# A state-space and mixture-of-experts block: the experts image by image, the first image's router inside the scan stage

**Trace summary.** The page is one execution under the profiler, slowest core; times in us unless marked ns, Lnnn a source line. Parts: engine busy times, 40 slices in busy tenths (PEclk is TensorE's granted clock), DMA queues, the critical chain, the costliest instruction groups (busy, mean ns, idle before and its releaser), DMA issues.

```text
span 1094.0 us, 8789 instructions
## 1 busy us (share of the span) xinstructions
PE 863.2 (79%) x2435; PEld 404.6 (37%) x2435; DVE 922.0 (84%) x846; ACT 596.7 (55%) x970; POOL 872.1 (80%) x323
## 2 busy tenths in 40 slices
PE   5748988998898798889988988898897765007992
PEld 4213333433343243333333433333333334007992
DVE  6179999999999999999999999999999954605774
ACT  1455757674766667566756574766654333103551
POOL 3069999999999999999999999999999900372441
PEclk9779999999999999999998999999898886557997
DMA  3334346565565655565653535353653400011224
GB/s 86 149 163 192 132 186 189 194 182 205 158 228 166 216 201 166 192 168 195 185 192 146 202 118 215 113 212 155 234 191 117 135 1 1 22 53 52 64 65 129
DMA packets 58051, 163.31 MB, mean 149 GB/s; under 512 B 6548, under 2 KB 36644, under 8 KB 41620
## 3 DMA queue, kind: packets, MB, share of 16 engines
q1 hardware_dynamic: 55076, 158.03, 42.2%
q0 software_dynamic: 2272, 4.67, 1.3%
q10 hardware_dynamic: 656, 0.07, 0.0%
HBM read 147.00 MB, written 15.75 MB: 149 GB/s over the span
## 4 chain that ended last, share of the span: by engine, by line
DVE 33%; POOL 23%; PE 18%; issue 17%; ACT 5%; DMA 2%; DVEq 1%; SPq 0%; POOLq 0%; ACTq 0%
DVE ring L767 21%; POOL ring L437 11%; DVE ring L752 7%; PE y_ps L1097 6%; PE work L1047 3%; POOL dt L414 3%; POOL slot_rows L482 3%; POOL u L417 3%; POOL ring L428 3%; PE da_ps L1192 2%; PE y_ps L1200 2%; ACT da_ps L595 1%; ACT L542 1%; PE da_ps L995 1%; ACT L546 1%
## 5 line engine op out<-in xcount | busy, mean ns | idle before, releaser
L437 POOL TENSOR_TENSOR ring<-ring,c_rep 128x2048 f32<-128x2048 f32 x127 | 572.4, 4528 | 28.4 <-DVE ring L767 28.3
L767 DVE TENSOR_TENSOR_SCAN ring<-da_ps,ring 128x1024 f32<-128x1024 f32 x256 | 570.5, 2269 | 5.3 <-ACT da_ps L595 5.3
L1097 PE MATMUL y_ps<-ring,ident 128*128 128x512 f32 x1024 | 486.6, 622 | 72.1 <-POOL ring L437 72.0
L595 ACT ACTIVATE da_ps<-dt,decay 128x512 f32<-128x512 f32 x512 | 330.0, 681 | 166.4 <-DVE ring L767 165.8
L1097 PEld LDWEIGHTS y_ps<-ring,ident 128*128 128x128 f32 x1024 | 197.1, 198 | 352.4 <-issue 231.8
L752 DVE TENSOR_TENSOR ring<-u_ps,b_rep 128x2048 f32<-128x2048 f32 x96 | 217.6, 2267 | 28.3 <-ACT u_ps L572 14.8
L428 POOL TENSOR_TENSOR ring<-u,b_rep 128x2048 f32<-128x2048 f32 x32 | 145.2, 4538 | 0.0
L1047 PE MATMUL work<-xpad,w_conv 128*128 128x512 f32 x256 | 127.1, 642 | 22.3 <-ACT xi L532 20.9
L677 ACT ACTIVATE ring<-da_ps,ring 128x128 f32<-128x128 f32 x156 | 44.5, 368 | 77.9 <-PE da_ps L1192 74.6
L1047 PEld LDWEIGHTS work<-xpad,w_conv 128*128 128x128 f32 x256 | 50.8, 204 | 94.9 <-issue 63.2
L488 POOL DMA_INDIRECT y_rows<-ring,idx_i x39 | 37.7, 967 | 54.5 <-DVE ring L968 54.0
(11 more groups left out here) (190 smaller groups left out, 660.3 us busy)
## 6 DMA issues: line engine op xcount, KB each, us to landing
b_rep<-bc_rows SPq DMA_DIRECT2D x64, 1024.0 KB, 4.7
c_rep<-bc_rows SPq DMA_DIRECT2D x64, 1024.0 KB, 4.8
slot_rows<-pad_row SPq DMA_DIRECT2D x8, 1096.5 KB, 11.6
ring<-slot_rows SPq DMA_DIRECT2D x39, 64.5 KB, 1.8
xpad<-in_L_ffn_W_dram SPq DMA_DIRECT2D x1, 2048.0 KB, 11.4
c_rep<-y_rows SPq DMA_DIRECT2D x8, 256.0 KB, 4.8
bc_rows<-xdbl SPq DMA_DIRECT2D x16, 64.0 KB, 1.9
out_dram<-b_rep SPq DMA_DIRECT2D x4, 256.0 KB, 2.5
```

The costliest lines, as they stand in the source:

```text
L437: pool.tensor_tensor(ring[:, step % RING, :], ring[:, step % RING, :], c_rep[:, g, :], ALU.mult).then_inc(cmul_done, 1)
L595: act.activation(da_ps[:, CH * (2 * p + i):CH * (2 * p + i) + CH], dt[:, n % 2, d, :], ACT.Exp, scale=decay[:, place(n)[0], d, s:s + 1]).t ...
L767: dve.tensor_tensor_scan(h, a, h, 0.0, ALU.mult, ALU.add).then_inc(scan_done, 1)
L1097: ins = pe.matmul(y_ps[d][:, :], ident[:, :], ring[:, step % RING, CH * i:CH * i + CH], start=False, stop=(SG * g + i == S - 1))
```

**Old kernel.**

| what | value |
|---|---|
| time of the profiled execution | 1,096.03 us, span 1,094.0 us |
| busy share: PE, VectorE, ScalarE, GpSimd | 79%, 84%, 55%, 80% |
| 500 to 820 us (scan stage): PE, VectorE, ScalarE, GpSimd busy | 286.41, 309.48, 202.36, 311.94 us of 320 |
| 870 to 930 us: PE, VectorE, ScalarE, GpSimd busy | 37.67, 31.62, 20.26, 6.70 us of 60 |
| 930 to 970 us: the same | 1.45, 17.06, 3.67, 19.70 us of 40 |
| 970 to 1040 us: the same | 48.91, 33.86, 25.89, 31.78 us of 70 |
| 1040 to 1075 us: the same | 33.90, 22.81, 18.57, 15.87 us of 35 |
| 1075 to 1094 us: the same | 0.00, 8.87, 0.00, 1.52 us of 19 |
| granted PE clock at 910-930, 930-970, 970-1040, 1040-1075 us | 0.59, 0.50, 0.82, 1.00 of full speed |

**Task.**

```python
x = x + L0_conv(gn(x))                 # four selective scans: rows and columns, forward and back
t = tokens(x)                          # (2, 1024, 128)
t = t + attend(ln(t))                  # scan over the IMAGES: image 1 mixes in image 0
t = t + moe(ln(t))

def attend(H):                         # running softmax over axis 0 (2 steps)
    e = tanh(H @ fc_w.T + fc_b) @ score_w
    # out[0] = H[0];  out[1] = softmax(e[0], e[1]) . (H[0], H[1])

def moe(x):                            # 8 experts, top 2, hidden size 512
    logits = x @ Wr + br
    top_p, top_idx = top_k(softmax(logits), 2)
    weights = top_p / top_p.sum(-1)
    xn = (x - mean) * rsqrt(var + 1e-5)
    h = gelu((xn * ln_g[e] + ln_b[e]) @ W1[e] + b1[e])     # for each expert e
    y = h @ W2[e] + b2[e]
    return sum of weights * y of the two chosen experts
```

**Change tried.** Image 0 and image 1 are sorted and run apart. Image 0's residual add, both normalisations, router, choice, sort and scatters are put between steps of units 12 to 15 of the scan stage; VectorE makes every input product from step 116 on. A slot table is dense for each image: 23 tiles of 128 slots instead of a span for each expert, 46 tiles in all instead of 39. An expert's W1, W2, b1, b2 and normalisation columns are put together in a DRAM table (`w_tab`, 1,158 columns of float32 on 128 rows for each expert) during units 1 to 3, and SyncE loads one expert's part for each tile into one of six buffers; VectorE's copies of weights are gone. Image 1's normalisations, the attention and its router stand between tiles of image 0's experts. The choice is made from the logits by two rounds of maximum, and the weights by a tanh of the logits' difference. Square roots are made by Newton steps. Small operations of the choice and the numbering keep one operand in PSUM.

```diff
+ALL_DVE = 8 * 14 + 4
-TILES = (2 * T + NE * (P - 1)) // P
+SPAN = P * HT                                 # HT = 8 token tiles of an image
+GT = (2 * SPAN + NE * (P - 1)) // P           # 23
+TILES = NI * GT                               # 46
 def by_dve(step):
-    return step % 4 != 3
+    return step % 4 != 3 or step >= ALL_DVE
@@ SyncE
-            sp.wait_ge(tiles_known, 2)
-            sp.wait_ge(s_scatter, 16 * 2 * NT)
-            for k in range(TILES):
-                at = sp.value_load(tab_i[0:1, 1, k:k + 1], min_val=0, max_val=SLOT_ROWS - P)
+            def load_weights(k, expert):
+                sp.dma_start(w_at[k % WR], w_tab[bass.ds(expert, 1), :, :].rearrange("a p c -> (a p) c")
+                             ).then_inc(s_w_at[k % WR], 16)
+            for k in range(TILES):
+                g, i = k // GT, k % GT
+                if i == 0:
+                    sp.wait_ge(tiles_known[g], 1)
+                expert = sp.value_load(tab_i[0:1, g, i:i + 1], min_val=0, max_val=NE - 1)
+                wait(sp, y_ready, k - WR + 1)
+                if k < WR:
+                    load_weights(k, expert)
+                if i == 0:
+                    sp.wait_ge(s_scatter[g], 16 * 2 * HT)
+                if k >= WR:
+                    load_weights(k, expert)
                 wait(sp, x_turned, k - 3)
                 wait(sp, dest_read, k - 3)
-                sp.dma_start(xs[:, k % 4, :], slots[bass.ds(at, P), :]).then_inc(s_xs[k % 4], 16)
+                sp.dma_start(xs[:, k % 4, :], slots[g][P * i:P * i + P, :]).then_inc(s_xs[k % 4], 16)
+                if k == GT + 6:
...
+                    results_back(0, GT)
@@ GpSimd
+                if step == 8 * 13 + 3:
+                    first_norm()
+                if step == 8 * 13 + 5:
+                    second_norm()
+                if step == 8 * 14 + 7:
+                    scatter_ready(0)
+                if 8 * 14 + 7 <= step < 8 * 15 + 7:
+                    for i in range(2):
+                        scatter(0, 2 * (step - 8 * 14 - 7) + i)
             for k in range(TILES):
+                if k == SCATTER_AT:                       # 19
+                    scatter_ready(1)
+                    for i in range(2 * HT):
+                        scatter(1, i)
                 pool.wait_ge(dest_read, k + 1)
                 pool.wait_ge(y_ready, k + 1)
@@ VectorE, scan stage
+                    if (n, j) == (13, 0):
+                        add_x(0, 0, y_ps[0][:, :], t_turned, 1, t_made[0])
+                    if (n, j) == (13, 2):
+                        add_x(0, 1, y_ps[0][:, :], t_turned, 2, t_made[0])
+                        stats(0, range(HT))
+                    if (n, j) == (14, 4):
...
+                        choose(0, y_ps[1])
+                    if (n, j) == (14, 7):
+                        dve.wait_ge(counted, 1)
+                        number(0, work)
@@ VectorE, loop over tiles
-                dve.tensor_copy(w1_at[:, k % 3, :], w1_sb[:, expert[k], :]).then_inc(w_ready, 1)
-                dve.tensor_copy(w2_at[:, k % 3, :], w2_sb[:, expert[k], :]).then_inc(w_ready, 1)
+                if k == 1:
+                    add_x(1, 0, work[:, :], fill, FILL["t", 1, 0], emptied)
+                    stats(1, range(4))
...
+                if k == 14:
+                    dve.wait_ge(mixed, HT)
+                    stats(1, range(HT))
+                    second_norm(1, small[1]["mv"][:, :, 1])
...
+                if k == 20:
+                    dve.wait_ge(filled5, 6)
+                    choose(1, bank[5])
+                    gap(1)
+                    dve.wait_ge(filled5, 7)
+                    number(1, bank[5])
@@ PE, loop over tiles
+                if k in (2, 3):
+                    turn7(k - 2, four(h_of[0], 4 * (k - 2)))
+                if k in (4, 5):
+                    fc7(k - 2, 0, k - 4)
...
+                if k == 18:
+                    pe.wait_ge(emptied5, 5)
+                    pe.wait_ge(emptied7, 7)
+                    logits(bank[5], xnT[1]).then_inc(filled5, 1)
+                if k == 19:
+                    pe.wait_ge(chosen_known[1], 1)
+                    slot_counts(bank[5]).then_inc(filled5, 1)
                 if k + 1 < TILES:
                     expand(k + 1)
                 reduce(k)
```

More of the change, by code:

```diff
@@ L110, in build @@
     bc_dram = nc.dram_tensor("bc_rows", (2, 2 * S, CH), F32).ap()
-    slots = nc.dram_tensor("slot_rows", (SLOT_ROWS, WROW), F32).ap()
-    y_rows = nc.dram_tensor("y_rows", (2 * T + 4 * P, C), F32).ap()
+    slots = [nc.dram_tensor(f"slot_rows{g}", (SLOT_ROWS, WROW), F32).ap() for g in range(NI)]
+    y_rows = nc.dram_tensor("y_rows", (2 * T + YR * P, C), F32).ap()
+    w_tab = nc.dram_tensor("w_tab", (NE, P, WT), F32).ap()
     with ExitStack() as ctx:
@@ new lines, in build @@
+        counted = sem("counted")
+        slots_known = [sem(f"slots_known{g}") for g in range(NI)]
+        tiles_known = [sem(f"tiles_known{g}") for g in range(NI)]
+        s_scatter = [sem(f"s_scatter{g}") for g in range(NI)]
+        gap_known, weighed = [sem(f"gap_known{g}") for g in range(NI)], [sem(f"weighed{g}") for g in range(NI)]
+        h_made = [sem(f"h_made{g}") for g in range(NI)]
+        shift_made = sem("shift_made")
+        filled5, emptied5, filled7, emptied7 = sem("filled5"), sem("emptied5"), sem("filled7"), sem("emptied7")
@@ L185, in build @@
+        s_y = [sem(f"s_y{i}") for i in range(YR)]
+        s_back = [sem(f"s_back{g}") for g in range(2 * NI)]
+        x_turned, x_ready, dest_read = sem("x_turned"), sem("x_ready"), sem("dest_read")
         y_ready, final = sem("y_ready"), sem("final")
@@ L211, in build @@
[L211 to L217, removed]
@@ L224, in build @@
[L224 to L233, removed]
@@ L242, in build @@
[L242 to L259, removed]
@@ new lines, in build @@
+        IC, RC = HT * C, HT * WROW
+        t_of = [tiles(flat(w_conv[:, 0, :, :, :], "p d k c -> p (d k c)")), tiles(flat_b[:, 0:IC])]
+        h_of = [tiles(flat_b[:, IC:2 * IC]), tiles(flat_b[:, 2 * IC:3 * IC])]
+        rows = [[pad0[:, RC * c:RC * c + RC].rearrange("p (n c) -> p n c", c=WROW) for c in range(2)],
+                [flat_b[:, 2 * T + RC * c:2 * T + RC * c + RC].rearrange("p (n c) -> p n c", c=WROW) for c in range(2)]]
+        xnT = [tT_sb[:, 0:IC], flat_c[:, 2 * IC:3 * IC]]
@@ new lines, in build @@
+        small = []
+        for g in range(NI):
+            names = ("stat", "mv", "r", "nm", "grow", "var", "x", "y", "z", "sq", "scale", "shift", "gap", "th", "w")
+            sizes = (6 * HT, 2 * HT, HT, HT, HT, HT, 2 * HT, 2 * HT, 2 * HT, HT, HT, HT, HT, HT, 2 * HT)
+            small.append(dict(zip(names, parts(rest[1 + g], *sizes))))
+            small[g]["stat"] = small[g]["stat"].rearrange("p (n s) -> p n s", s=6)
+            small[g]["mv"] = small[g]["mv"].rearrange("p (n s) -> p n s", s=2)
@@ new lines, in build @@
+        free_a = flat(w_out[:, 0, :, :, :], "p r d c -> p (r d c)")
+        free_b = flat(w_z[:, 0, :, :], "p d c -> p (d c)")
+        free_c = flat(w_skip[:, 0, :, :], "p d c -> p (d c)")
+        picked, chosen, over = parts(free_a, 2 * EN, EN, EN)
+        best, top, of_expert, first_tile = parts(free_b, 2 * HT, HT, NE, NE)
+        past = free_a[:, 0:GT * (NE - 1)].rearrange("p (k e) -> p k e", e=NE - 1)
+        over = over.rearrange("p (e i) -> p e i", e=NE)
+        tab_f, last_tile = free_c[:, 0:GT], [last_tiles[:, NE * g:NE * g + NE] for g in range(NI)]
@@ L294, in _, with results_back @@
             sp.dma_start(br_sb[:, :], br.rearrange("(a e) -> a e", a=1).to_broadcast([P, NE])).then_inc(s_moe, 16)
+            x_image, out_image = ([a[g].rearrange("h w c -> (h w) c").rearrange("(n p) c -> p n c", p=P) for g in range(NI)]
+                                  for a in (x, out))
+            def results_back(g, tiles_done):
+                for i in range(YR):
+                    sp.wait_ge(s_y[i], 16 * len(range(i, tiles_done, YR)))
+                for half in range(2):
+                    for c in range(2):
+                        first = T * c + SPAN * g + SPAN // 2 * half
+                        sp.dma_start(y_back[g][:, c, 4 * half:4 * half + 4, :],
+                                     y_rows[first:first + SPAN // 2, :].rearrange("(n p) c -> p n c", p=P)
+                                     ).then_inc(s_back[2 * g + half], 16)
             def rows_of(n, first, g):
@@ L366, in _ @@
+                if k == TILES - 3:
+                    sp.wait_ge(final, 2 * HT)
+                    sp.dma_start(out_image[0], t_of[0]).then_inc(s_out, 16)
+            results_back(1, TILES)
+            for half in range(2):
+                sp.wait_ge(final, 2 * HT + HT * (half + 1))
+                sp.dma_start(out_image[1][:, 4 * half:4 * half + 4, :], t_of[1][:, 4 * half:4 * half + 4, :]).then_inc(s_out, 16)
+            sp.wait_ge(s_out, 16 * 3)
         @block.gpsimd
@@ L438, in times_c, with dest_columns @@
```

(179 more changed lines are left out.)

700 lines of the change are left out of this document (369 added, 331 removed).

**After the run.** Run time went up by 0.89%.

The changed kernel took 1,103.07 us, the median of four runs (1,100.95 to 1,105.3), beside 1,092.97 us for the kernel before. The ratio is 1.0089, with a 95% interval from 1.0063 to 1.0116: slower by 0.9%. The profiled execution took 1,100.95 us, with a span of 1,098.8 us where the kernel before had 1,094.0.

The account below looks back on a forecast made before the run. VectorE and GpSimd, 97% busy, fill the scan stage; waits bound the tail. Scan end near 892 us, first tile 901, tile 23 1014, loop end 1068, plus about 14 sum to 1,082; predicted 1,081, range 1,060 to 1,106.

Parts of the forecast that it names:

- The last scan ends near 892 us, by VectorE's added work alone.: Scan stage: VectorE gets some 18 us of added operations, so its last scan moves from 873.7 to near 892 us.
- GpSimd ends before VectorE.: Scan stage: GpSimd loses three products (13.6 us), gets sixteen scatters at 1.27 us and two dozen small operations, and ends first.
- The first tile starts near 901 us, 9 us after the last scan.: Start of the tail: image 0's first tile waits for the tile table, a weight load and the slot load, until near 901.
- Tile 23 starts 113 us after the first.: Tail: tile 19 near 977 us, then selection and numbering (10), scatters (20), landing and loads (7); tile 23 near 1014.
- A tile takes 2.3 to 2.4 us in the second half.: Loop over tiles: the last twenty-three tiles take 2.3 to 2.4 us each and end near 1068 us.
- The rival named on the other side: Loop: weight loads at 184 GB/s make a tile over 3 us, some 30 us more, ending near 1,110; chance of slower 0.21.
- The forecast's 2.1 us a tile for weights and slots: Loop: loading about 0.59 MB a tile, with its slots, takes about 2.1 us at 350 GB/s, leaving PE no slack.
- The end takes 14 us, as it has half the rows.: After the last tile: the end, 20 us before, has half the rows and takes about 14 us.

**Why the prediction was wrong.**

The forecast was 1,081 us, 11 us faster; measured were 1,103.07 us, 0.9% slower. The time lies in the stated range, but on the other side. The main cause is that the scan stage had no room for the router. With image 0's router left out of that stage, and all else of the change in place, the kernel took 1,084.06 us, 0.9% faster than the kernel before; with it, 0.9% slower. It costs 19 us there, twice the 9.7 us or so for which it holds VectorE. The scan stage grew by 24.4 us, and the whole tail gave back only 19.6. Of the 16.8 us between the forecast's sum (1,082 us) and the measured span (1,098.8 us), 6.2 lie in the scan stage, 4.6 before the first expert product, 1.7 in the loop over tiles and 4.3 behind it. So the scan stage alone does not explain the miss.

- *The last scan ends near 892 us, by VectorE's added work alone.* This step failed: it put the waits at nothing. VectorE's added work was forecast at 18 us and measured at 16.3 (about 9.7 for the router, 6.6 for three products); the last scan ended at 898.2 us, 24.4 us later than before. The missing 8.1 us are waits. PE took its instructions in program order, and in two units a product that waited for the router to empty a PSUM bank stood ahead of a sum that VectorE needed: 4.66 and 3.72 us of idle time. With those sums put first, the kernel took 1,096.53 us, 0.72 points less, about 8 us. A third idle time of VectorE, 4.59 us where it was 1.06 before, stayed; there GpSimd prepared the next unit's input late, behind the small operations of the router. That is read from the traces and from no run of its own.
- *GpSimd ends before VectorE.* This failed too. In the last eight steps GpSimd took 6.98 us a step, with two scatters between products, where VectorE took 6.56, and its last product ended at 900.5 us, after VectorE's last scan. That it was relieved of products was right in kind: with the products back on GpSimd the kernel took 1,111.11 us, 8.4 us more than the changed kernel beside it.
- *The first tile starts near 901 us, 9 us after the last scan.* Its first product came 13.6 us after it. VectorE's last two products took 4.42 us instead of 2.43 while GpSimd's last product still ran, and the tile table came behind them. PE's order asks for the second tile's slots before the first tile's product, and these landed 4.31 us after their issue, behind weight loads of 579 KB.
- *Tile 23 starts 113 us after the first.* From first product to first product it was 114.1 us. The length was right by two errors that cancelled: tile 19 came 71.1 us after the first instead of 76, and from there to tile 23 it took 42.9 us instead of 37. In these lie the nearly empty 29 us of image 1's scatters, and 3.6 us for products of image 0's last tiles, which PE's order had left behind the wait for image 1's slots. The forecast had let all of image 0's tiles run within that wait.
- *A tile takes 2.3 to 2.4 us in the second half.* This held: from tile 23 to the last tile it took 2.41 us a tile, and from the first product of tile 23 to the end of the loop 54.7 us instead of 54. The rival named on the other side, weight loads that pace the loop, is real, though smaller than the 3 us it was priced at. With weights loaded for six tiles only, the kernel took 1,089.79 us, about 15 us less, and these tiles 2.02 us each. The forecast's 2.1 us a tile for weights and slots is 1.9 us by its own rate (0.66 MB at 350 GB/s); with the results written back it is 2.1. From 1,040 to 1,060 us the changed kernel moved 330 GB/s with its DMA engines 95% busy, so the queue's rate before, 350 GB/s, was a fair bound. By the Trainium skill, DMA: Bandwidth & Descriptors, section Where 436 GB/s comes from, memory gives a core about 358 GB/s. The trace is near it: 330 GB/s in this stretch, and 366 GB/s at the most in a stretch of 10 us (from 1,052 us).
- *The end takes 14 us, as it has half the rows.* This term was too small: it took 18.3, where the kernel before took 20.6. It has half the rows, but the same chain: the last result's scatter, its landing in 2.24 us, the load back in 3.46 us, 16 operations that weigh and add, 0.36 us each and one behind the other, and the store.

The forecast treated the scan stage as one full engine whose work could be added to. It was a ring of engines (from 500 to 820 us before the change VectorE and GpSimd were 97% busy, PE 90%, ScalarE 63%), and an insertion in one delayed the others in their fixed order.

**What to carry to other kernels.**

Before work is moved from an idle tail into a stage that two engines fill to 97%, expect it to cost at least its full busy time there, and each wait that it puts into an engine's fixed order on top (here 19 us for about 9.7 us of VectorE's work): list what stands behind every new wait, and put the sums or loads that others need ahead of it. The same holds where two halves of a loop meet: here PE's transposes for image 1 stood ahead of the last products of image 0. Work gained by overlap in the tail (here 104 us between the last scan and the first product) is worth only what the merged loop does not take back in a fresh serial stretch (29 us of scatters), more tiles (46 for 39), and traffic. When on-chip copies of weights are traded for loads from memory, bytes per tile over the rate of the queues is a pace of its own, and the small loads issued between the big ones land later (here 4.8 us at the median instead of 1.8).

**What the runs showed of the hardware.**

VectorE's products with both inputs in SBUF waited for GpSimd's. Two of them, of 1,024 columns each, took 2.43 us in the kernel before, where GpSimd's last product ended 0.2 us after they began. They took 4.42 us in the changed kernel, where it ran for 2.2 us of them, and 7.31 us with the input products back on GpSimd, where it ran for 4.5 us of them. In the latter two they ended 2.2 us after GpSimd's product. With the products back on GpSimd a cast of 23 columns, 0.42 us otherwise, took 5.01 us: it ended at 908.58 us, and GpSimd's product beside it at 908.54. The input products, with one operand in PSUM, took 2.27 us beside GpSimd's products all through the scan stage, and the small operations of the choice 0.21 to 0.27 us. Eight statistics operations, with one input in SBUF, took 1.64 us in a row beside a GpSimd product (from 737.30 us). The Trainium skill, GPSIMD Engine Reference, section Specifications, says that GpSimd shares its SBUF interfaces with VectorE, with contention for VectorE's instructions in a 2-port mode or with two inputs in SBUF; the product of two SBUF tiles agrees. The cast has one input, and no run shows what made it wait.

PE's granted clock fell in the scan stage behind the wait of 6.71 us. It was 1.00 of full speed from 700 to 730 us, and 0.50, the lower of its two levels (1.2 GHz of 2.4), from 737.4 to 739.2 us. While the next sum ran it was 0.72 in the mean, and the sum took 4.99 us for 8 pieces instead of 3.60 at full clock. So a wait on PE also cost the next sum 1.4 us.
